# First-row QKV weights cast on ScalarE, W1 on VectorE and W2 in pieces, in place of DRAM casts ahead of the work

**Profile.** The page is one execution under the profiler, slowest core; times in us unless marked ns, Lnnn a source line. Parts: engine busy times, 40 slices in busy tenths (PEclk is TensorE's granted clock), DMA queues, the critical chain, the costliest instruction groups (busy, mean ns, idle before and its releaser), DMA issues.

```text
span 4056.3 us, 54234 instructions; the slowest of 8 cores (3974.2 to 4056.3 us)
## 1 busy us (share of the span) xinstructions
PE 3258.4 (80%) x17908; PEld 1264.0 (31%) x17908; DVE 1377.8 (34%) x2283; ACT 1653.4 (41%) x1884; POOL 553.2 (14%) x885
## 2 busy tenths in 40 slices
PE   0339988889899988897899888897799988715980
PEld 0114222234444222333344222343343222202430
DVE  3100254435001343435421443353420443174307
ACT  0003567753321567832321667822212677602200
POOL 1000011101100010112310110012410111015105
PEclk9869699999999798998899989998898899957995
DMA  8991333231335222331654322331754222016556
GB/s 144 148 133 42 97 101 106 94 111 73 100 109 151 90 93 87 107 143 55 207 189 148 106 95 84 105 135 56 230 171 123 91 89 81 30 64 187 182 154 210
DMA packets 209161, 478.65 MB, mean 118 GB/s; under 512 B 29317, under 2 KB 66254, under 8 KB 207680
## 3 DMA queue, kind: packets, MB, share of 16 engines
q1 hardware_dynamic: 152160, 315.47, 25.2%
q0 software_dynamic: 35232, 126.15, 12.1%
q10 hardware_dynamic: 21504, 33.56, 2.2%
HBM read 382.49 MB, written 149.45 MB: 131 GB/s over the span
## 4 chain that ended last, share of the span: by engine, by line
PE 60%; DVE 13%; DMA 7%; issue 7%; ACT 5%; another core or an unknown queue 4%; POOL 3%; DVEq 0%; SPq 0%; ACTq 0%; POOLq 0%
PE P L464 11%; PE P L259 10%; PE P L441 9%; PE P L276 6%; PE P L297 6%; PE P L252 5%; PE P L352 5%; ACT ak L838 4%; DVE s6c L477 4%; PE P L318 3%; PE P L283 2%; DVE pool L545 2%; DVE pool L532 2%; DMA h2s<-h_d 1%
## 5 line engine op out<-in xcount | busy, mean ns | idle before, releaser
L838 ACT ACTIVATE ak<-P,expb 128x1024 bf16<-128x1024 f32 (+3 forms) x1280 | 1211.8, 989 | 451.1 <-PE P L276 224.3
L259 PE MATMUL P<-g,wring 128*128 128x512 bf16 x2048 | 473.1, 389 | 167.7 <-ACT g L819 134.4
L276 PE MATMUL P<-qst,ak 64*128 64x512 bf16 (+3 forms) x2560 | 497.2, 382 | 81.7 <-ACT ak L838 70.2
L297 PE MATMUL P<-ak,vsb 128*64 128x512 bf16 (+3 forms) x2560 | 517.6, 401 | 0.1
L441 PE MATMUL P<-ak,wring 128*128 128x512 bf16 x2048 | 467.8, 392 | 44.4 <-DMA wring<-w_t 38.5
L464 PE MATMUL P<-wring,g 128*128 128x512 bf16 x2048 | 446.9, 381 | 0.6 <-DMA wring<-w_r 0.6
L352 PE MATMUL P<-wpj,g 128*128 128x512 bf16 x1024 | 319.0, 407 | 89.8 <-DVE pool L532 85.9
L819 ACT CAST g<-P 128x512 bf16<-128x512 f32 x256 | 148.1, 587 | 541.0 <-PE P L259 340.0
L259 PEld LDWEIGHTS P<-g,wring 128*128 128x128 bf16 x2048 | 202.3, 100 | 426.9 <-issue 202.0
L441 PEld LDWEIGHTS P<-ak,wring 128*128 128x128 bf16 x2048 | 204.7, 101 | 306.6 <-issue 82.5
L883 ACT ACTIVATE g<-P,b1c 128x1024 bf16<-128x1024 f32 x128 | 142.6, 1114 | 363.9 <-PE P L441 361.6
(11 more groups left out here) (111 smaller groups left out, 2551.7 us busy)
## 6 DMA issues: line engine op xcount, KB each, us to landing
wring<-w_r SPq DMA_DIRECT2D x256, 256.0 KB
xa<-x SPq DMA_DIRECT2D x64, 512.0 KB, 4.0
xin<-x SPq DMA_DIRECT2D x64, 512.0 KB, 4.9
x_d<-pool POOLq DMA_DIRECT2D x64, 512.0 KB, 3.1
wring<-w_t SPq DMA_DIRECT2D x128, 256.0 KB
xin<-x_d SPq DMA_DIRECT2D x64, 512.0 KB, 6.0
y<-pool POOLq DMA_DIRECT2D x64, 512.0 KB
wring<-wqk_t SPq DMA_DIRECT2D x64, 256.0 KB
```

The costliest lines, as they stand in the source:

```text
L259: m = e.matmul(out=out, lhsT=w[:, ci * 128:(ci + 1) * 128], rhs=h1T[:, ci * T + qc * 512:ci * T + (qc + 1) * 512], start=(ci == 0), stop=( ...
L276: m = e.matmul(out=sp[:, hh * 512 + n0:(hh + 1) * 512], lhsT=kst[hp % 2][hh * 64:hh * 64 + 64, kt * 128:(kt + 1) * 128], rhs=qst[hh * 64:h ...
L297: e.matmul(out=PC[hh * 64:(hh + 1) * 64, n % 2 * 512 + n0:(n % 2 + 1) * 512], lhsT=vsb[:, kt * D + (2 * hp + hh) * HD:kt * D + (2 * hp + h ...
L838: e.activation(out=attb[s % 4].rearrange("p (h q) -> p h q", h=2)[:, :, n0:512], in_=PS[s % 2].rearrange("p (h q) -> p h q", h=2)[:, :, n0 ...
```

**Timings so far.**

| | us |
|---|---|
| Median of 3 runs (lowest to highest) | 4067.01 (4066.56 to 4096.35) |
| Profiled execution: time | 4057.82 |
| Profiled execution: span of the slowest core (core 3) | 4056.3 |
| Spans of the eight cores | 3974.2 to 4056.3 |
| First K matmul | 127.5 |
| TensorE busy of 0 to 125 | 15.17 |
| TensorE busy of 125 to 292 | 52.07 |
| TensorE busy of 292 to 419 | 126.71 |
| TensorE busy of 419 to 900 | 425.92 |

**Task.**

```python
# x: (32, 2048, 1024) f32; core c takes rows 4c to 4c+3
h = layernorm(x)
q, k, v = split(h @ w_qkv)                     # 16 heads of 64
att = softmax(causal(q @ k.T / 8)) @ v
x2 = x + layernorm(att @ w_proj)
h2 = layernorm(x2)
scores = h2 @ w_router                         # top 1024 of 2048 tokens of a row
sel = take(h2, top_idx)
update = sigmoid(top_scores) * (gelu(sel @ W1 + b1) @ W2 + b2)
y = x2 + layernorm(h2 with update added at top_idx)
```

**Modification.** The first row's K, V and Q weights are loaded in f32 into six 128x1024 staging buffers, cast by ScalarE into the ring or into V's buffer, and stored from there as bf16 for the later rows. The first row's x tiles use four buffers in place of two, interleaved with the stage loads. VectorE runs the first LayerNorm ahead of the constants and of the router row's sum. After it VectorE casts W1 in 32 pieces, which GpSimd's queue loads into four f32 buffers and stores from two bf16 buffers; VectorE waits for the last store before it goes on. W2 is cast by eight DRAM transfers of 512 rows, issued at every 32nd step of the first attention. Waits are changed to match.

```diff
...
+CASTS = [("kq", i) for i in range(NW)] + [("v", i) for i in range(NC)] + [("kq", i) for i in range(NW, 2 * NC)]
+NST = 6
+WFIRST = [next(p for p in range(2 * NC, 2 * NC + NW) if p % NW == b) for b in range(NW)]
...
+        stage = [g1[:, 32768 + i * 4096:32768 + (i + 1) * 4096].bitcast(F32) for i in range(NST)]
+        wf = [pool16[:, i * D:(i + 1) * D] for i in range(4)]
+        def xa_of(r, t):
+            return xin[t % 2] if r == 0 and t % 4 >= 2 else xina[t % 2]
+        def xa_sem(r, t):
+            if r == 0:
+                return sem[f"d_xb{t % 2}" if t % 4 >= 2 else f"d_xa{t % 2}"], 16 * (t // 4 + 1)
+            return sem[f"d_xa{t % 2}"], 16 * (4 + (r - 1) * 8 + t // 2 + 1)
...
                 p = WPOS[(kind, r, i)]
-                e.wait_ge(sem[f"d_w{p % NW}"], 16 * (p // NW + 1))
+                if p < 2 * NC:
+                    e.wait_ge(sem["a_cw"], CASTS.index(("kq", i)) + 1)
+                else:
+                    e.wait_ge(sem[f"d_w{p % NW}"], 16 * ((p - WFIRST[p % NW]) // NW + 1))
                 return wring[p % NW]
...
                     if u == 32:
-                        e.wait_ge(sem["d_wv"], 16 * (r + 1))
+                        if r == 0:
+                            e.wait_ge(sem["a_cw"], CASTS.index(("v", NC - 1)) + 1)
+                        else:
+                            e.wait_ge(sem["d_wv"], 16 * r)
...
-            e.wait_ge(sem["v_c"], 3)
+            e.wait_ge(sem["v_c"], 2)
...
                 if r == 0:
                     e.wait_ge(sem["d_wp"], 16)
+                    e.wait_ge(sem["v_c"], 3)
...
+            e.wait_ge(sem["g_io"], 3)
+            e.tensor_scalar(out=ident_f, in0=iota[:, 0:128], scalar1=iotac,
+                            scalar2=None, op0=ALU.is_equal).then_inc(sem["v_c"], 1)
+            e.wait_ge(sem["v_c"], 1)
+            e.tensor_copy(out=ident_b, in_=ident_f).then_inc(sem["v_c"], 1)
+            for t in range(NT):
+                ln_stats(0, t)
+                if t > 0:
+                    ln_keep(0, t - 1)
+                ln_norm(0, t)
+            ln_keep(0, NT - 1)
...
-            for t in range(NT):
-                ln_stats(0, t)
-                if t > 0:
-                    ln_keep(0, t - 1)
-                ln_norm(0, t)
-            ln_keep(0, NT - 1)
+            for i in range(NF):
+                e.wait_ge(sem[f"d_l{i % 4}"], 16 * (i // 4 + 1))
+                if i >= 2:
+                    e.wait_ge(sem[f"d_s{i % 2}"], 16 * (i // 2))
+                e.tensor_copy(out=h2s[i % 2], in_=wf[i % 4]).then_inc(sem["v_pr"], 1)
+            e.wait_ge(sem["d_s0"], 16 * NF // 2)
+            e.wait_ge(sem["d_s1"], 16 * NF // 2)
...
+            def cast(n):
+                kind, i = CASTS[n]
+                e.wait_ge(sem[f"d_st{n % NST}"], 16 * (n // NST + 1))
+                if kind == "v":
+                    dst = wv_all[:, i * D:(i + 1) * D]
+                else:
+                    dst = wring[i % NW]
+                    if i >= NW:
+                        e.wait_ge(sem["t_u"], WPLAN[i - NW][1])
+                        e.wait_ge(sem[f"d_wk{i % NW}"], 16 * (i // NW))
+                e.copy(out=dst, in_=stage[n % NST]).then_inc(sem["a_cw"], 1)
+                e.wait_ge(sem["a_cw"], n + 1)
+                if kind == "v":
+                    e.dma_start(out=wv_r.ap()[i * 128:(i + 1) * 128, :], in_=dst
+                                ).then_inc(sem["d_wvs"], 16)
+                else:
+                    e.dma_start(out=wqk_t.ap()[(i + NC) % (2 * NC)].rearrange("p c j -> p (c j)"),
+                                in_=dst).then_inc(sem[f"d_wk{i % NW}"], 16)
+            for n in range(NW + NC):
+                cast(n)
+            n = NW + NC
             for u in range(NU):
                 unit(0, u)
+                while n < len(CASTS) and WPLAN[CASTS[n][1] - NW][1] == u + 1:
+                    cast(n)
+                    n += 1
...
-            for k in (1, 0):
-                e.dma_start(out=wqk_t.ap()[k * NC:(k + 1) * NC].rearrange("t p c j -> (t p) (c j)"),
-                            in_=wqk_d.ap()[k * NC:(k + 1) * NC].rearrange("t p c j -> (t p) (c j)")
-                            ).then_inc(sem[f"d_ck{k}"], 16)
-                if k == 1:
-                    e.dma_start(out=wv_r.ap(), in_=wv_d.ap()).then_inc(sem["d_cv"], 16)
+            e.wait_ge(sem["g_io"], 4)
+            for t in range(NT):
+                ln_rstd(0, t)
             e.dma_start(out=wpj.rearrange("p (m d) -> p m d", d=D),
                         in_=wproj_d.ap().rearrange("(m p) d -> p m d", p=128)
                         ).then_inc(sem["d_wp"], 16)
             e.dma_start(out=b2row, in_=b2_d.ap()).then_inc(sem["d_b2"], 16)
-            e.wait_ge(sem["g_io"], 4)
-            for t in range(NT):
-                ln_rstd(0, t)
-            for k in range(4):
-                e.dma_start(out=w1_t.ap()[k * 8:(k + 1) * 8].rearrange("t p c j -> (t p) (c j)"),
-                            in_=w1_d.ap()[k * 8:(k + 1) * 8].rearrange("t p c j -> (t p) (c j)")
-                            ).then_inc(sem["d_c1"], 16)
-            for k in range(4):
-                e.dma_start(out=w2_r.ap()[k * D:(k + 1) * D, :],
-                            in_=w2_d.ap()[k * D:(k + 1) * D, :]).then_inc(sem["d_c2"], 16)
+            e.wait_ge(sem["v_c"], 3)
+            for i in range(NF + 1):
+                if i < NF:
+                    if i >= 4:
+                        e.wait_ge(sem["v_pr"], i - 3)
+                    e.dma_start(out=wf[i % 4], in_=w1_d.ap()[i].rearrange("p c j -> p (c j)")
+                                ).then_inc(sem[f"d_l{i % 4}"], 16)
+                if i > 0:
+                    e.wait_ge(sem["v_pr"], i)
+                    e.dma_start(out=w1_t.ap()[i - 1].rearrange("p c j -> p (c j)"),
+                                in_=h2s[(i - 1) % 2]).then_inc(sem[f"d_s{(i - 1) % 2}"], 16)
...
+                            if r == 0 and (step(0, qc, hp, kt)) % 32 == 16:
+                                k = step(0, qc, hp, kt) // 32
+                                if k < 8:
+                                    e.dma_start(out=w2_r.ap()[k * 512:(k + 1) * 512, :],
+                                                in_=w2_d.ap()[k * 512:(k + 1) * 512, :]
+                                                ).then_inc(sem["d_c2"], 16)
...
-                if r + t >= 2:
+                if r == 0:
+                    if t >= 4:
+                        e.wait_ge(sem["v_hp"], t - 3)
+                else:
                     e.wait_ge(sem["v_hp"], r * NT + t - 1)
                 if r >= 2 and t < 2:
                     e.wait_ge(sem["t_st"], NJ * (r - 1))
-                e.dma_start(out=xina[t % 2],
+                e.dma_start(out=xa_of(r, t),
                             in_=x_d.ap()[r * T + t * 128:r * T + (t + 1) * 128, :]
-                            ).then_inc(sem[f"d_xa{t % 2}"], 16)
+                            ).then_inc(xa_sem(r, t)[0], 16)
+            def sload(n):
+                kind, i = CASTS[n]
+                if n >= NST:
+                    e.wait_ge(sem["a_cw"], n - NST + 1)
+                if kind == "v":
+                    src = wv_d.ap()[i * 128:(i + 1) * 128, :]
+                else:
+                    src = wqk_d.ap()[(i + NC) % (2 * NC)].rearrange("p c j -> p (c j)")
+                e.dma_start(out=stage[n % NST], in_=src).then_inc(sem[f"d_st{n % NST}"], 16)
...
-            aload(0, 0)
-            aload(0, 1)
-            e.dma_start(out=wr_rep, in_=wr_d.ap().to_broadcast([128, D])).then_inc(sem["d_wr"], 16)
-            for t in range(2, NT):
+            for t in range(4):
                 aload(0, t)
-            e.dma_start(out=b1c, in_=b1_d.ap()).then_inc(sem["d_b1"], 16)
-            e.wait_ge(sem["d_ck1"], 16)
-            for i in range(NW):
-                wload("kq", 0, i)
-            e.wait_ge(sem["d_cv"], 16)
-            vload(0)
-            for i in range(NW, 2 * NC):
-                if i == NC:
-                    e.wait_ge(sem["d_ck0"], 16)
-                wload("kq", 0, i)
+            for n in range(len(CASTS)):
+                sload(n)
+                if n % 2 == 1 or n >= NW:
+                    t = 4 + (n // 2 if n < NW else NW // 2 + n - NW)
+                    if t < NT:
+                        aload(0, t)
+                if n == NW + NC:
+                    e.dma_start(out=wr_rep, in_=wr_d.ap().to_broadcast([128, D])
+                                ).then_inc(sem["d_wr"], 16)
+                    e.dma_start(out=b1c, in_=b1_d.ap()).then_inc(sem["d_b1"], 16)
             e.wait_ge(sem["d_b1"], 16)
             e.wait_ge(sem["d_b2"], 16)
             e.wait_ge(sem["a_u"], 64)
+            e.wait_ge(sem["d_wvs"], 16 * NC)
+            for b in range(NW):
+                e.wait_ge(sem[f"d_wk{b}"], 16 * len(range(b, 2 * NC, NW)))
...
-                    e.wait_ge(sem["d_c1"], 16 * 4)
-                    e.wait_ge(sem["d_c2"], 16 * 4)
```

(39 more changed lines are left out.)

**Forecast.** Weight transfer, not arithmetic, was taken as the bound. 4067 - 155 (earlier first attention) + 5 (W1's wait) + 10 (bursts) = 3927 us; it predicted 3925 us, range 3885 to 3970 us.

**Effect.** The kernel now needs 4.3% less time.

The changed kernel takes 0.9568 of the time before, with a 95% interval of 0.9524 to 0.9612: 4.3% less. Medians of all ten executions are 3991.66 us (3892.7 to 4188.08) against 4093.42 us (4066.56 to 4340.09). The profiled execution took 3929.83 us, and its cores spanned 3827.4 to 3928.3 us.

What follows compares the result with a forecast made beforehand.

Steps and rivals of the forecast that it cites:

- W2's casts: In the first attention, where K loads have little slack: eight casts now fall there; 10 us charged in all for bursts.
- waits for ring weights: First row's projections: TensorE mostly idle with the DMA engines full, in 31 us waits for weights up to 292 us.
- The LayerNorm's end: First row: sixteen x tiles need at least 65 to 70 us; with fifteen stage loads between them, 95 us instead of near 125.
- the floor: First LayerNorm: a tile's statistics, reciprocal, normalization and copy take about 4 us, so sixteen need at least 65 to 70 us.
- The router row: First LayerNorm: it no longer waits 35 us for this row.
- Back-to-back projections: First row after LayerNorm: K, V and Q run without a gap, 3 x 55 = 166 us, ending about 262 instead of 419 us.
- the first two terms: LayerNorm ending at 95 us, then projections of 166 us: together they bring the first attention forward by some 155 us.
- W1's loop: Beside the projections: 4 to 5 us a tile, ending near 240 to 265 us; perhaps 5 us of wait.
- The feared turn to slower: W1 at 10 us a tile holds VectorE until 420 us, W2 starves K loads 20 us more: about 4085 us; chance 0.02.

**Why the prediction was right, and which terms of it were off.**

**The forecast of a clear gain was right, and the time lies in the range.** It said 3925 us, which is 142 us under the time before. Medians of the cores in the profiles differ by 142 us (4020.1 and 3878.0), and the timed executions by 4.3%, which is more: 0.9568 of 4067 us is 3891 us. So the time lies 6 us above the lower end of the range of 3885 to 3970 us, and the gain was forecast some 34 us too small. That the medians of the cores give just 142 us is partly luck: the projections end 29 us sooner than forecast, and W2's casts and the later rows take that back.

**Main cause: W1's and W2's casting transfers no longer share the DMA engines with the first row's projections.** In the kernel before with those casts alone moved into the first attention, the last Q copy came at 299.5 us instead of 424.4. In the changed kernel with those casts alone put back at the start, it came at 390.6 us instead of 240.5, and the total was 4046.9 to 4071.5 us. Between 125 and 292 us in core 3 before, TensorE was busy for 52.07 us at a granted clock of 0.67; with the casts away the projections fill 167 us with 166.68 us of matmuls. It is not how full the engines are that counts: in the changed kernel W1 passes in the same stage at a DMA share of 0.79, and the K stores are waited for only 1.1 us. By the packets, the engines take the queues in turn, a cast's packet takes 3.9 us and a packet of W1's new loads and stores 0.18 us. No run changed the size of W1's and W2's packets alone, so this second part is read from the traces and not tested.

**Which wait it was, was in the main misread.** The prediction named waits for ring weights, 31 us each. The trace has one such wait of 31.2 us, and 140.1 us in four waits of ScalarE for the store of an earlier K block. Of three pieces of 30 to 32 us in the chain, given to another core or an unknown queue, the last was for ring weights, with a store late beside it, and the two before it were for stores. With the weights already in SBUF and the casts back, the waits for K stores were 155.2 us. Loading the weights directly would thus not have closed the hole by itself; it closed because the stores could land.

**The LayerNorm's end was mis-sized: 95 us forecast, 73 us measured** (in core 1; the first K copy came 60 us sooner in the median core). The 31 loads of 512 KB that the estimate put before 95 us are some 173 GB/s; with plain f32 loads, casts on ScalarE and bf16 stores beside them the engines moved 311 GB/s in the first 73 us. VectorE waited 10.1 us in all for x tiles in that time, so its and GpSimd's chain of about 4 us a tile, which the prediction gave as the floor, was nearly reached.

**The router row was not worth its 35 us.** The prediction counted this wait as removed. With LayerNorm ahead of it and four x buffers, but K, V and Q still cast in DRAM, the first K copy came only 13 us sooner (123.0 against 136.4), since an x tile took 35.55 us to land in its place. With those casts cut into 24 pieces and interleaved with the x tiles, it came at 88.6 us: 34 us more, from order and smaller casts together. The last 13 us of the 60, to 75.9 us, are the difference to the changed kernel, which has direct loads and casts on ScalarE; no run has these alone.

**Back-to-back projections of 166 us: right.** 57.23 + 55.25 + 55.27 us = 167.75 us, at granted clock 1.00. Together the first two terms brought the end of the projections forward by 184 us, not by some 155 us.

**W1's loop cost nothing; 5 us were forecast.** Its last store is issued at 219.7 us, and none takes over 7.6 us to land, so all is done ahead of the last Q copy at 240.9 us in core 1, and TensorE was busy for 167.74 of the 168 us beside it.

**W2's casts were under-sized: 10 us forecast, about 22 us measured.** The first attention took 448 us from first to last exponential; with the casts moved behind it, 426 us. The median core loses 7 us in the first query chunk, and 10 us in one place: before the third chunk's first exponential ScalarE stands for 10.7 us (0.5 with the casts away), while the second chunk itself takes 95.3 us from first to last exponential (95.1 with the casts away). In core 1 two casts go out at 389.5 and 392.6 us, and the K load for that third chunk, issued at 394.1 us behind them, takes 21.6 us to land; with the casts away the slowest K load of core 3 took 5.6 us. The Trainium skill, page "DMA: Bandwidth & Descriptors" (Queues, rings and completion order), says that each DMA engine takes turns between its queues packet by packet; the long landing times agree with a K load that shares every engine with a cast, and so do the equal counts of 192 packets on each of three queues between 150 and 200 us before the change. A lower clock after dense projections is ruled out as the cause: it is 0.50 from 250 to 300 us either way.

**The feared turn to slower did not come.** It needed 10 us for each W1 piece; 32 stores were issued in the 123 us from 97.1 to 219.7 us, about 4 us each.

Open: why the gain of the median core shrinks from 153.5 us at the end of the first attention to 142 us at the end. It is still 153 us at the end of the second row's attention, so the loss lies in rows that the change does not touch. Each profile is one execution, and later rows spread by tens of us between cores.

**What to carry to other kernels.**

Ask of every casting DRAM-to-DRAM transfer issued early what else must land meanwhile, and count its price to the others in turns: their packets on one engine times the time of one cast packet. Here the victims were mostly stores of results, and earlier weights alone did not help them. Delay the casts that nobody needs yet, and test that alone before rebuilding how the urgent weights come in; it gave 125 of 184 us for a few lines, and cutting up and pacing the casts that are needed gave 34 of the other 60. Then look in the trace at when the delayed casts really go out. Those meant for every 32nd step of the attention left unevenly, and two that went out 3 us apart just ahead of a K load stand before the largest single loss, 10 of 22 us. Before two rates are compared, look at whether they count the source or the result.

**What the runs showed of the hardware.**

- DMA engines take their queues in turn, one packet of each, whatever its length: 192, 192 and 192 packets on three queues between 150 and 200 us before, of which the casts' took 3.90 us each and the others 0.15 to 0.17 us. The casts had 93.6% of the engines' time.
- A cast between DRAM tensors cost the engines as much time as the way over SBUF, in the two stretches compared here. Per MB of f32 source the casts took 4.5 us of all engines (10.48 MB read in 50 us at 93.6%). In the first 73 us after, plain loads took 3.2 us per MB (19.01 MB at 83.0%), and the bf16 stores 1.3 us for the same MB (3.67 MB at 13.1%), 4.5 us together. The counted 127 and 311 GB/s hide this: the first gives a cast by its bf16 result.
- The harm of casts in the attention did not double with their volume: with W1's and W2's casts in it the attention took 449 us (454 and 459 us in the two kernels with LayerNorm first), with W2's alone 448 us, with none 426 us.
- Casts behind the attention cost more than in it: 50 us more to the first GELU, against 22 us saved.
- The first attention began at a granted clock of 0.50, which is the lower level of 1.2 GHz. It came after 168 us of dense matmuls at 1.00 and 13 us with few, with or without casts beside the attention. Before the change it was also 0.50 from 440 to 480 us, behind 127 us of dense matmuls.
